# Perceiver cross attention on one core: K and V of each context chunk by one level of Strassen's product

## Chip, cores and metric

The kernel runs on one core of a Trainium2 chip. The metric is the device time in microseconds (us), the median of 3 runs. The core has the engines TensorE (PE; PEld is its weight load), VectorE (DVE), ScalarE (ACT), GpSimd (POOL) and SyncE (SP, which here only issues DMAs).

## What is computed

```python
# x: 1 x 256 x 512, ctx_1024: 1 x 25088 x 512, all float32
def _L0_xattn_ref(Q, K, V, Wq, bq, Wk, bk, Wv, bv):      # H = 16, DK = 64; reshaped to (B, -1, H, DK)
    ...
    q, k, v = proj(Q, Wq, bq), proj(K, Wk, bk), proj(V, Wv, bv)    # proj: x @ W.T + b
    scores = jnp.einsum('bhqd,bhkd->bhqk', q, k) / jnp.sqrt(jnp.float32(DK))
    attn = jax.nn.softmax(scores, axis=-1)
    out = jnp.einsum('bhqk,bhkd->bhqd', attn, v)
...
x = x + _L0_xattn_ref(_layernorm(x), ctx_1024, ctx_1024, Wq, bq, Wk, bk, Wv, bv)
x = x + _L0_attn_ref(_layernorm(x), w_in, kernel_offsets, kernel_amplitudes, kernel_sharpness)
x = x + _L0_ffn_ref(_layernorm(x), Wg, W1, W2, W3)       # 8 experts, top 2
```

The reshape to 16 heads of 64 takes two projected rows of 512 together: even rows carry heads 0 to 7, odd rows 8 to 15. So the kernel works with 8 heads of 64 columns (`NB = 8`) and two parities r (even query rows against even context rows, odd against odd).

## The kernel before

The context, 25088 rows of 512, comes in 49 chunks of 512 columns (`NCH = 49`, `CH = 512`), turned so that the 512 features lie on 4 x 128 partitions (`DT = 4`). Every product is made of float16 parts: a value is split into its rounded high half and the rest, the low half, and a product takes three matmuls, high x high, low x high, high x low (`THREE`). Each engine runs its own program; `cross_steps` runs `step(c, odd)` for c from -1 to 49 on all of them (c = -1, 0, 1 and the last ones written out, the others in a loop), and semaphores order the engines.

In step c:

- SP loads the context of chunk c + 3 (`load_chunk`, in `step` behind the transposes of group 0) and turns P (`turn_p`, a DMA transpose for the high and one for the low half, L239). w_in, for the stage behind, is loaded at the very start.
- ScalarE rounds the context of chunk c + 2 (`ctx_highs`, L355) and GpSimd subtracts to get its low half (`ctx_lows`, L306), in 4 pieces of 512 columns each.
- TensorE projects chunk c + 1 (`project`, L828): 8 units u, 4 for K (128 features of K by 512 columns of context) and 4 for V (128 context columns by 512 features of V), 12 matmuls of 512 columns each, into the 4 banks of `ps_proj` in turn. A unit waits until the unit of 4 before has been split (`proj_low`).
- ScalarE and VectorE split each unit's result into halves: `proj_highs` (L362 and L364), `proj_lows` (L573 and L576).
- For each of the 4 groups g (2 heads each) of chunk c TensorE makes the scores (L845, 12 matmuls into the two banks of `ps_s`), VectorE takes the maxima (L584 `cmax`, L591 `nmax`), ScalarE the exponentials (L390, four with their sums) and P's high half (L401), VectorE P's low half (L610). TensorE weighs V with the P of two groups earlier (L864, 24 matmuls, into `ps_o`).
- Once for each half chunk, VectorE takes the difference of the maxima (`dmax`, L604), ScalarE its exponential (`alpha`, L372), GpSimd rescales the sums `l_acc` and `o_acc` (`rescale`, L319, L321, L324) and VectorE adds `ps_o` to `o_acc` (L617).

On TensorE, the order for a group is scores, unit 2g, weighing, unit 2g + 1. On ScalarE it is: high half of unit 2g - 1, a context piece, exponentials, high half of unit 2g, P's high half. Behind the last chunk come a second attention over the 256 rows and the experts (L948, L971).

Of the kernel before, what the change touches and what calls it, by code (L numbers as in the profile page):

```python
# [69 lines left out]
def layer(nc, x, ctxt, wq, wk, wv, bv, cols, w_in, wg, w1, w2, w3, out):  # L70
    with ExitStack() as ctx:
# [95 lines left out]
        state_ready = sem("state_ready")  # L167
        ctx_high, ctx_low = sem("ctx_high"), sem("ctx_low")
        proj_done, proj_high, proj_low = sem("proj_done"), sem("proj_high"), sem("proj_low")
# [43 lines left out]
        def _(sp):  # L213
# [800 lines left out]
```

## Time and profile before

| | |
|---|---|
| median of 3 runs | 1722.85 us (1722.69 to 1724.3) |
| profiled execution: its time, its span | 1723.75 us, 1722.0 us |
| mean granted TensorE clock | 0.974 |
| busy, share of the span | PE 96%, PEld 54%, DVE 63%, ACT 64%, POOL 21% |
| first scores of chunk 0, last scores of chunk 48 start at | 50.55 us, 1344.51 us |
| DMA queues | 215.93 MB, busy 51.6% of 16 engines for the main queue |

The span goes from the first to the last instruction of one profiled execution. A row of the timeline is "start, duration, engine, line, operation, output <- inputs, shape, count", with the idle time before it and what ended that in brackets. Durations of instructions that follow each other on one engine can overlap by 0.1 us or so; the time from start to start is what one costs its queue. Matmul durations contain the way through the array.

### The profile page before, as it was taken

To read this page: it belongs to the slowest core of one execution; us is meant where nothing else is said; L and a number is where in the kernel's file an instruction comes from. 1 tells how busy PE (TensorE), PEld (TensorE's weight loads), DVE (VectorE), ACT (ScalarE), POOL (GpSimd) and SP (SyncE) were. 2 spreads that over 40 slices of the span, in tenths; PEclk is the share of its full clock that TensorE was granted. 3 is DMA by queue.
4 is the path that set the end of the run, shared out by engine and by line. 5 is a ranking of instruction groups with operands and counts; after the bars stand their busy time and mean duration, and the time that the engine had idled before them with its cause. 6 is when DMAs were issued, how large, how long until landed. Compare 5 with 4: busy or idle time off the path is not lost.

```text
span 1722.0 us, 38963 instructions
## 1 busy us (share of the span) xinstructions
PE 1661.5 (96%) x14196; PEld 930.2 (54%) x14196; DVE 1090.8 (63%) x1559; ACT 1095.7 (64%) x2775; POOL 365.8 (21%) x500
## 2 busy tenths in 40 slices
PE   6999999999999999999999999999999587999998
PEld 3455555555555555555555555555555365777776
DVE  4666666666666666666666666666666556676765
ACT  3676676766766667666676666666666435555554
POOL 3222222222222222222222222322222100000000
PEclk9999999999999999999999999999999775999999
DMA  6466554555545555455554655545554470465551
GB/s 239 83 127 124 108 122 103 128 122 110 122 100 131 119 112 123 97 134 113 114 126 97 133 106 120 128 97 130 106 122 83 81 251 1 148 214 189 207 195 50
DMA packets 442396, 215.93 MB, mean 125 GB/s; under 512 B 416736, under 2 KB 422880, under 8 KB 435568
## 3 DMA queue, kind: packets, MB, share of 16 engines
q1 hardware_dynamic: 442064, 215.07, 51.6%
q8 instruction: 29, 0.48, 0.1%
q10 hardware_dynamic: 288, 0.27, 0.1%
q14 instruction: 15, 0.12, 0.0%
HBM read 111.96 MB, written 0.56 MB: 65 GB/s over the span
## 4 chain that ended last, share of the span: by engine, by line
PE 94%; DVE 2%; ACT 1%; DMA 1%; issue 1%; POOL 0%; SPq 0%; DVEq 0%; ACTq 0%; POOLq 0%
PE ps_proj L828 60%; PE ps_proj L948 9%; PE ps_s L845 9%; PE ps_o L864 8%; PE ps_o L971 4%; PE ps_s L904 1%; PE ps_proj L884 1%; PE ps_proj L915 1%; DVE wsp L655 1%; DMA ctx_f<-ctxt_dram 1%; PE ps_o L891 0%; PE ps_o L807 0%; ACT prob L390 0%; POOL ctx_s L306 0%; DVE cmax L584 0%
## 5 line engine op out<-in xcount | busy, mean ns | idle before, releaser
L828 PE MATMUL ps_proj<-ctx_s,wk_s 128*128 128x512 f16 x2352 | 542.1, 381 | 9.4 <-POOL ctx_s L306 9.4
L828 PE MATMUL ps_proj<-wv_s,ctx_s 128*128 128x512 f16 x2352 | 540.2, 379 | 0.0
L390 ACT ACTIVATE prob<-ps_s,nmax 128x256 f32<-128x256 f32 x784 | 360.5, 471 | 231.5 <-DVE nmax L591 231.5
L306 POOL TENSOR_TENSOR ctx_s<-ctx_f,ctx_s 128x512 f16<-128x512 f32 x196 | 230.6, 1177 | 908.8 <-ACT ctx_s L355 908.8
L828 PEld LDWEIGHTS ps_proj<-ctx_s,wk_s 128*128 128x128 f16 x2352 | 216.2, 98 | 264.7 <-issue 23.9
L828 PEld LDWEIGHTS ps_proj<-wv_s,ctx_s 128*128 128x128 f16 x2352 | 215.4, 98 | 252.7 <-issue 20.3
L573 DVE SCALAR_TENSOR_TENSOR k_s<-ps_proj,bk_s,k_s 128x512 f16<-128x512 f32 x196 | 147.1, 751 | 222.7 <-ACT k_s L362 222.7
L610 DVE SCALAR_TENSOR_TENSOR p_s<-prob,p_s 128x1024 f16<-128x1024 f32 x196 | 240.2, 1226 | 55.1 <-ACT p_s L401 55.1
L584 DVE TENSOR_REDUCE cmax<-ps_s 128x4 f32<-128x1024 f32 x196 | 239.1, 1220 | 25.7 <-PE ps_s L845 25.6
L576 DVE TENSOR_TENSOR v_s<-ps_proj,v_s 128x512 f16<-128x512 f32 x196 | 134.5, 686 | 186.5 <-ACT v_s L364 186.5
L401 ACT ACTIVATE p_s<-prob 128x1024 f16<-128x1024 f32 x196 | 210.4, 1073 | 0.1
L864 PEld LDWEIGHTS ps_o<-v_s,pt_s 128*128 128x128 f16 x4704 | 165.4, 99 | 54.5 <-DMA pt_s<-p_s 8.4
L948 PE MATMUL ps_proj<-x_s,wsp 128*128 128x256 f16 x1536 | 179.9, 274 | 4.2 <-issue 3.2
L364 ACT ACTIVATE v_s<-ps_proj 128x512 f16<-128x512 f32 x196 | 117.9, 602 | 101.3 <-PE ps_proj L828 101.3
L864 PE MATMUL ps_o<-v_s,pt_s 128*128 128x64 f16 x4704 | 171.3, 194 | 8.1 <-DMA pt_s<-p_s 8.1
L845 PE MATMUL ps_s<-k_s,q_s 64*128 64x256 f16 x2352 | 163.6, 272 | 10.6 <-ACT prob L390 10.6
L948 PEld LDWEIGHTS ps_proj<-x_s,wsp 128*128 128x128 f16 x1536 | 151.0, 98 | 36.2 <-issue 3.5
L390 ACT ACTIVATION_READ_ACCUMULATOR prob<-ps_s,nmax 128x1 f32 x784 | 158.8, 203 | 0.0
L845 PEld LDWEIGHTS ps_s<-k_s,q_s 64*128 64x128 f16 x2352 | 99.3, 94 | 102.2 <-issue 87.7
L362 ACT ACTIVATE k_s<-ps_proj,bk_s 128x512 f16<-128x512 f32 x196 | 135.6, 692 | 10.2 <-PE ps_proj L828 6.9
L655 DVE SCALAR_TENSOR_TENSOR wsp<-wst,wsp 128x1024 f16<-128x1024 f32 x96 | 114.6, 1222 | 31.3 <-ACT wsp L428 31.3
L355 ACT ACTIVATE ctx_s<-ctx_f 128x512 f16<-128x512 f32 x196 | 121.3, 620 | 0.5 <-DMA ctx_f<-ctxt_dram 0.5
(118 smaller groups left out, 904.1 us busy)
## 6 DMA issues: line engine op xcount, KB each, us to landing
ctx_f<-ctxt_dram SPq DMA_DIRECT2D x49, 1024.0 KB, 5.1
wst<-w_dram SPq DMA_DIRECT2D x96, 512.0 KB, 4.2
pt_s<-p_s SPq DMA_TRANSPOSE x392, 3.2
w_in_sb<-w_in_dram SPq DMA_DIRECT2D x1, 3072.0 KB, 11.6
tisa<-tisa_scores SPq DMA_DIRECT2D x3, 1024.0 KB, 14.1
w_f<-wk_dram SPq DMA_DIRECT2D x1, 1024.0 KB, 7.9
w_f<-wv_dram SPq DMA_DIRECT2D x1, 1024.0 KB, 11.9
w_f<-wq_dram SPq DMA_DIRECT2D x1, 1024.0 KB, 13.6
```

The source lines that it names most:

```text
L306: pool.tensor_tensor(out=ctx_s[odd][1][:, t, :], in0=ctx_f[odd][:, t, :], in1=ctx_s[odd][0][:, t, :], op=ALU.subtract).then_inc(ctx_low, 1)
L362: act.activation(k_s[odd][0][:, g, :], ps, ACT.Identity, bias=bk_s[:, g:g + 1]).then_inc(proj_high, 1)
L390: ins = act.activation(prob[:, g % 2, (2 * b + r) * HC:(2 * b + r + 1) * HC], ps_s[:, b, r * HC:(r + 1) * HC], ACT.Exp, bias=nmax[odd][:, ...
L401: act.activation(p_s[:, g % 2, 0, :], prob[:, g % 2, :], ACT.Copy, scale=P_SCALE).then_inc(p_high, 1)
L573: dve.scalar_tensor_tensor(out=k_s[odd][1][:, g, :], in0=ps, scalar=bk_s[:, g:g + 1], in1=k_s[odd][0][:, g, :], op0=ALU.add, op1=ALU.subtr ...
L576: dve.tensor_tensor(v_s[odd][1][:, g - 4, :], ps, v_s[odd][0][:, g - 4, :], ALU.subtract).then_inc(proj_low, 1)
L584: dve.tensor_reduce(cmax[:, g % 2, :], ps_s[:, :, :].rearrange("p b (r k) -> p (b r) k", r=2), AX, ALU.max).then_inc(cmax_done, 1)
L610: dve.scalar_tensor_tensor(out=p_s[:, g % 2, 1, :], in0=prob[:, g % 2, :], scalar=P_SCALE, in1=p_s[:, g % 2, 0, :], op0=ALU.mult, op1=ALU. ...
L828: ins = pe.matmul(ps_proj[:, u % 4, :], lhsT, rhs, start=(t == 0 and n == 0), stop=(t == DT - 1 and n == 2))
L845: ins = pe.matmul(ps_s[:, head, r * HC:(r + 1) * HC], q_s[a][rows, g, r * P:(r + 1) * P], k_s[odd][b][rows, g, r * HC:(r + 1) * HC], start ...
L864: ins = pe.matmul(ps_o[:, vg // 2, col:col + DK], pt_s[:, vg, a, 4 * head + tile, :], v_s[vodd][b][:, tile, u * DK:(u + 1) * DK], start=(i ...
L948: ins = pe.matmul(ps_proj[:, u % 2, m * T:(m + 1) * T], wsp[a][:, (u // 2) % 2, m, col:col + P], x_s[b][:, t, :], start=(t == 0 and k == 0 ...
```

## The change

K and V of a chunk are each a product of two 512 x 512 matrices. Both are cut into 2 x 2 blocks of 256, and instead of the 8 block products there are 7 (Winograd's form of Strassen's product), of sums of blocks. Each block product is a unit of 12 matmuls of 256 columns. With A the weights and B the context:

- sums of the context, float32, on GpSimd (`ctx_sums`): T1 = B12 - B11, T3 = B22 - B12, T2 = B22 - T1, T4 = T2 - B21. `ctx_highs` rounds B11, B21 (with the layout of the tile, one instruction of 1024 elements), then B22 (512), T1 and T2, T3 and T4 (1024 each) on ScalarE, and `ctx_parts` subtracts on GpSimd in the same pieces. A step has two halves h; the sums and the first piece stand in half 0, the three others in half 1.
- sums of the weights, once at the start, on VectorE for K and on GpSimd for V.
- the block products M1 to M7 are added up in PSUM as far as possible: M1 and M2 in bank 0 (C11). ScalarE copies M1 to another bank (`seed`, with K's bias), M6 is added on top (U2); ScalarE copies M5 to SBUF (`copy_m5`), VectorE writes U4 = U2 + M5 to a third bank (`add_u4`); M7 goes on top of U2 (U3), VectorE writes C22 = U3 + M5 over M5 (`add_c22`); M3 goes on top of U4 (C12), M4 on top of U3 (C21).
- the 4 blocks are then split into halves as before (`block_highs`, `block_lows`). Half 0 of a step is K of the next chunk, half 1 its V.

The orders of all engines are new, and w_in's load moves from the start to the last but one step, since its tile now lies where the context's tiles were.

```diff
+        M1, M5, M6, M2, M7, M3, M4 = (0, 0, 0), (3, 3, 3), (4, 4, 1), (1, 1, 0), (5, 5, 1), (6, 2, 2), (2, 6, 1)
+        def bank(h, role):
+            return (0, (1, 2)[h], (2, 1)[h], 3)[role]
...
-            sp.dma_start(w_in_sb[:, :, :], w_in).then_inc(w_in_loaded, 16)
...
+                    if isinstance(c, int) and c == NCH - 2 and g == 0:
+                        sp.wait_ge(ctx_low, DT * NCH)
+                        sp.dma_start(w_in_sb[:, :, :], w_in).then_inc(w_in_loaded, 16)
...
+            def ctx_sums(k, odd):                                  # GpSimd
...
+                pool.wait_ge(ctx_loaded[odd], 8 * k + (16 - 8 * odd))
+                if after(k, -1):
+                    pool.wait_ge(ctx_low, DT * k)
+                pool.tensor_tensor(out=t1, in0=b12, in1=b11, op=ALU.subtract).then_inc(t_sum, 1)
+                pool.tensor_tensor(out=t3, in0=b22, in1=b12, op=ALU.subtract).then_inc(t_sum, 1)
+                pool.wait_ge(t_sum, 4 * k + 1)
+                pool.tensor_tensor(out=t2, in0=b22, in1=t1, op=ALU.subtract).then_inc(t_sum, 1)
+                pool.wait_ge(t_sum, 4 * k + 3)
+                pool.tensor_tensor(out=t4, in0=t2, in1=b21, op=ALU.subtract).then_inc(t_sum, 1)
+            def ctx_parts(k, odd, half):
+                high, low = ctx_s[odd]
+                if half == 0:
+                    ctx_sums(k, odd)
+                    if after(k, -2):
+                        pool.wait_ge(unit_done, 2 * UNITS * (k - 1))
+                    pool.wait_ge(t_sum, 4 * k + 4)
+                    pool.wait_ge(ctx_high, 2 * k + 1)
+                    pool.tensor_tensor(out=low[:, 0:2, :, :]..., in0=ctx_f[odd][:, :, 0:QUARTER], in1=high[:, 0:2, :, :]...,
+                                       op=ALU.subtract).then_inc(ctx_low, 1)
+                else:
+                    pool.wait_ge(ctx_high, 2 * k + 2)
+                    pool.tensor_tensor(out=low[:, 2, :, :], ...)
+                    for n in range(2):
+                        pool.wait_ge(t_high, 2 * k + n + 1)
+                        pool.tensor_tensor(out=low[:, 3 + 2 * n:5 + 2 * n, :, :], in0=t_f[:, 2 * n:2 * n + 2, :, :], ...)
...
             def step(c, odd):                                      # GpSimd
-                for g in range(NG):
+                for h in range(2):
                     if exists(c, 2):
-                        ctx_lows(c + 2, odd, (g,))
-                    if exists(c, -1) and g == 0:
+                        ctx_parts(c + 2, odd, h)
+                    if exists(c, -1) and h == 0:
                         rescale(c - 1, 1, 1 - odd)
-                    if exists(c, 0) and g == 2:
+                    if exists(c, 0) and h == 1:
                         rescale(c, 0, odd)
...
+            def seed(k, h):                                        # ScalarE
+                act.wait_ge(unit_done, UNITS * g + 1)
+                ...act.wait_ge(block_low, 4 * g - 1)
+                ...act.activation(b, a, ...)                        # K: two instructions of 256 with bias
+            def copy_m5(k, h):
+                act.wait_ge(unit_done, UNITS * g + 2)
+                ...act.wait_ge(c22_done, g)
+                act.activation(m5_f[:, :, :], half_bank(bank(h, 3)), ACT.Copy).then_inc(m5_done, 1)
...
             def step(c, odd):                                      # ScalarE
+                for h in range(2):
+                    block_highs(c + h, 1 - h, C21, ...); seed(c + 1, h); p_highs(*back(c, 2 * h, 1))
+                    alphas(...); copy_m5(c + 1, h); exps(c, 2 * h, odd); ctx_highs(c + 2, odd, h); p_highs(c, 2 * h)
+                    block_highs(c + 1, h, which, 1 - odd)           # which: C11, C22, C12
+                    exps(c, 2 * h + 1, odd)
...
+            def add_u4(k, h):                                      # VectorE
+                dve.wait_ge(unit_done, UNITS * g + 3)
+                dve.wait_ge(m5_done, g + 1)
+                ...dve.tensor_tensor(c_, b, m5_f[:, :, :], ALU.add).then_inc(u4_done, 1)
+            def add_c22(k, h):
+                dve.wait_ge(unit_done, UNITS * g + 5)
+                dve.tensor_tensor(half_bank(bank(h, 3)), half_bank(bank(h, 1)), m5_f[:, :, :], ALU.add).then_inc(c22_done, 1)
...
             def step(c, odd):                                      # VectorE
+                for h in range(2):
+                    block_lows(c + h, 1 - h, C21, ...); maxima(c, 2 * h, odd); p_lows(*back(c, 2 * h, 1))
+                    add_u4(c + 1, h); add_o(c - 1, h); p_lows(c, 2 * h); add_c22(c + 1, h)
+                    maxima(c, 2 * h + 1, odd); step_max(c, h, odd)  # step_max: dmax
+                    block_lows(c + 1, h, which, 1 - odd)            # which: C11, C22, C12
...
+            def unit(k, odd, h, m):                                # TensorE; g = 2 * k + h
+                if m == M1:
+                    if h == 0 and not first:
+                        pe.wait_ge(ctx_low, DT * (k + 1))
+                    ...pe.wait_ge(block_low, 4 * g - 3)
+                elif m == M5:
+                    ...pe.wait_ge(block_low, 4 * g - 2)
+                elif m == M6:
+                    pe.wait_ge(seeded, g + 1)
+                elif m == M7:
+                    pe.wait_ge(u4_done, g + 1)
+                elif m == M4:
+                    pe.wait_ge(c22_done, g + 1)
+                for sub in range(2):
+                    for t in range(2):
+                        for i, (a, b) in enumerate(THREE):
+                            ...
+                            ins = pe.matmul(ps_proj[:, bank(h, role), sub * QUARTER:(sub + 1) * QUARTER], lhsT, rhs, ...)
...
             def step(c, odd):                                      # TensorE
+                for h in range(2):
+                    for half, (before, between, behind) in ((0, (M1,), (M5, M6), (M2, M7)), (1, (), (M3,), (M4,))):
+                        g = 2 * h + half
+                        units(*before); scores(c, g, odd); units(*between)
+                        weigh(*back(c, g, PV_LAG)); units(*behind)
```

Where two or three calls stand in one line here, or a condition is left out, the order is that of the program.

## Rows read from the trace of the kernel before

**Rows 1.** The page, the chain that ended last: its shares by line

```profile
PE ps_proj L828 60%; PE ps_proj L948 9%; PE ps_s L845 9%; PE ps_o L864 8%; PE ps_o L971 4%; PE ps_s L904 1%; PE ps_proj L884 1%; PE ps_proj L915 1%; DVE wsp L655 1%; DMA ctx_f<-ctxt_dram 1%; PE ps_o L891 0%; PE ps_o L807 0%; ACT prob L390 0%; POOL ctx_s L306 0%; DVE cmax L584 0%
```

**Rows 2.** Busy time of each engine in a stretch, first to last scores

```profile
core 0: us, PE busy (x) PEld busy (x) DVE busy (x) ACT busy (x) POOL busy (x), PEclk, DMA share, GB/s
50.55:1344.51 1293.96, 1293.96 (x11473) 664.24 (x11474) 821.33 (x1149) 887.27 (x2395) 345.73 (x473) 1.00 0.54 115
```

**Rows 3.** Timeline, TensorE, a quarter of a chunk

```profile
700.89 2.75 PE L828 MATMUL ps_proj<-ctx_s,wk_s 128*128 128x512 f16 x12
...
703.58 0.83 PE L845 MATMUL ps_s<-k_s,q_s 64*128 64x256 f16 x12
...
704.34 2.76 PE L828 MATMUL ps_proj<-ctx_s,wk_s 128*128 128x512 f16 x12
...
706.94 0.86 PE L864 MATMUL ps_o<-v_s,pt_s 128*128 128x64 f16 x24
...
707.64 2.75 PE L828 MATMUL ps_proj<-ctx_s,wk_s 128*128 128x512 f16 x12
```

**Rows 4.** Timeline, TensorE, in the experts

```profile
1562.07 2.78 PE L948 MATMUL ps_proj<-x_s,wsp 128*128 128x256 f16 x24
1564.69 1.46 PE L971 MATMUL ps_o<-wsp,hh_s 128*128 128x512 f16 x6
```

**Rows 5.** Timeline, GpSimd: a small and two 512-element instructions

```profile
700.29 0.20 POOL L319 TENSOR_TENSOR l_acc<-l_acc,alpha 128x8 f32<-128x8 f32 x1 [1.01 <-ACT alpha L372]
...
700.46 1.04 POOL L321 TENSOR_TENSOR o_acc<-o_acc,alpha 128x512 f32<-128x512 f32 x1
...
725.11 1.15 POOL L306 TENSOR_TENSOR ctx_s<-ctx_f,ctx_s 128x512 f16<-128x512 f32 x1 [5.59 <-ACT ctx_s L355]
```

**Rows 6.** Timeline, ScalarE

```profile
709.25 1.07 ACT L401 ACTIVATE p_s<-prob 128x1024 f16<-128x1024 f32 x1
...
710.20 0.22 ACT L372 ACTIVATE alpha<-dmax 128x8 f32<-128x8 f32 x1
...
717.17 0.60 ACT L364 ACTIVATE v_s<-ps_proj 128x512 f16<-128x512 f32 x1 [0.79 <-PE ps_proj L828]
...
717.67 0.62 ACT L355 ACTIVATE ctx_s<-ctx_f 128x512 f16<-128x512 f32 x1
...
719.61 0.47 ACT L390 ACTIVATE prob<-ps_s,nmax 128x256 f32<-128x256 f32 x1 [1.32 <-DVE nmax L591]
...
721.42 0.61 ACT L364 ACTIVATE v_s<-ps_proj 128x512 f16<-128x512 f32 x1
```

**Rows 7.** Timeline, VectorE

```profile
703.68 1.23 DVE L610 SCALAR_TENSOR_TENSOR p_s<-prob,p_s 128x1024 f16<-128x1024 f32 x1 [0.19 <-ACT p_s L401]
...
704.82 0.68 DVE L617 TENSOR_TENSOR o_acc<-o_acc,ps_o 128x512 f32<-128x512 f32 x1
...
705.42 1.22 DVE L584 TENSOR_REDUCE cmax<-ps_s 128x4 f32<-128x1024 f32 x1
...
706.67 0.16 DVE L591 SCALAR_TENSOR_TENSOR nmax<-cmax,nmax 128x4 f32<-128x4 f32 x1
...
706.78 0.75 DVE L573 SCALAR_TENSOR_TENSOR k_s<-ps_proj,bk_s,k_s 128x512 f16<-128x512 f32 x1
```

**Rows 8.** Timeline, a split on VectorE and the scores that wait for it

```profile
55.69 0.75 DVE L573 SCALAR_TENSOR_TENSOR k_s<-ps_proj,bk_s,k_s 128x512 f16<-128x512 f32 x1 [1.97 <-ACT k_s L362]
...
56.60 0.83 PE L845 MATMUL ps_s<-k_s,q_s 64*128 64x256 f16 x12
```

**Rows 9.** Timeline, VectorE and GpSimd at the same time

```profile
24.09 2.29 DVE L549 SCALAR_TENSOR_TENSOR wv_s<-w_f,wv_s 128x2048 f16<-128x2048 f32 x1 [2.21 <-ACT wv_s L413]
...
24.73 2.67 POOL L306 TENSOR_TENSOR ctx_s<-ctx_f,ctx_s 128x512 f16<-128x512 f32 x1 [5.97 <-ACT ctx_s L355]
...
726.05 0.23 DVE L591 SCALAR_TENSOR_TENSOR nmax<-cmax,nmax 128x4 f32<-128x4 f32 x1
```

**Rows 10.** The page, DMA issues: the load of w_in

```profile
w_in_sb<-w_in_dram SPq DMA_DIRECT2D x1, 3072.0 KB, 11.6
```

**Rows 11.** Busy time of each engine in a stretch of the last chunk

```profile
1350.00:1355.00 5.00, 1.61 (x34) 1.24 (x29) 3.29 (x5) 1.78 (x6) 0.00 (x0) 0.58 0.57 107
```

More of the change, by code:

```diff
@@ L528, in _ @@
+            weight_sums(0)
+            for n in range(4):
+                weight_low(0, n)
+                first_low(n)
             turned(0)
             dve.wait_ge(small_loaded, 32)
[L530 removed]
+            link(dve.tensor_scalar(bk_s[:, :], bk_sb, W_SCALE, None, ALU.mult))
+            dve.tensor_tensor(bk_d[:, :], bk_s[:, 0:2], bk_s[:, 2:4], ALU.subtract).then_inc(bias_ready, 1)
             for r in range(2):
@@ L629, in step @@
-                    if isinstance(c, int) and c == -1 and g == 1:
+                        p_lows(c, 2 * h)
+                    if exists(c, 1):
+                        add_c22(c + 1, h)
+                    if exists(c, 0):
+                        maxima(c, 2 * h + 1, odd)
+                        step_max(c, h, odd)
+                    if exists(c, 1):
+                        for which in (C11, C22, C12):
+                            block_lows(c + 1, h, which, 1 - odd)
+                    if isinstance(c, int) and c == -1 and h == 1:
@@ L790, in _ @@
             pe.wait_ge(ident_ready, 1)
+            for n in (1, 2):
+                for t in range(DT):
+                    pe.matmul(ps_proj[:, n, t * P:(t + 1) * P], ident[:, :], ident[:, :], start=(t == 0), stop=(t == DT - 1),
+                              skip_group_check=True)
             turn(0)
@@ new lines, in scores @@
+            def scores(c, g, odd):
+                if g == 0:
+                    pe.wait_ge(block_low, 8 * c + 4)
+                if isinstance(c, int) and c == 0 and g == 0:
+                    pe.wait_ge(q_ready, 1)
+                if g >= 1 or after(c, -1):
+                    pe.wait_ge(exp_done, NG * c + g)
+                for r in range(2):
+                    for n, (a, b) in enumerate(THREE):
+                        for head in range(2):
+                            rows = slice(DK * head, DK * head + DK)
+                            ins = pe.matmul(ps_s[:, head, r * HC:(r + 1) * HC], q_s[a][rows, g, r * P:(r + 1) * P],
+                                            k_s[odd][b][rows, g, r * HC:(r + 1) * HC], start=(n == 0), stop=(n == 2))
+                ins.then_inc(s_done, 1)
@@ new lines, in step, with units @@
+            def step(c, odd):
+                for h in range(2):
+                    def units(*which):
+                        for m in which:
+                            if exists(c, 1):
+                                unit(c + 1, 1 - odd, h, m)
+                    for half, before, between, behind in ((0, (M1,), (M5, M6), (M2, M7)), (1, (), (M3,), (M4,))):
+                        g = 2 * h + half
+                        units(*before)
+                        if exists(c, 0):
+                            scores(c, g, odd)
+                        units(*between)
+                        vc, vg = back(c, g, PV_LAG)
+                        if exists(vc, 0):
+                            weigh(vc, vg, odd if g >= PV_LAG else 1 - odd)
+                        units(*behind)
+                    if isinstance(c, int) and c == -1 and h == 0:
+                        project_q()
+                    if isinstance(c, int) and c == -1 and h == 1:
```

459 lines of the change are left out of this document (286 added, 173 removed).

## The prediction

> **What bounds the kernel now.** I read the chain that ended last first: 60% of it is the projection line L828 on TensorE [rows 1]. The table by stretches then shows that from the first scores (50.55 us) to the last (1344.51) TensorE is busy all the time, at full clock: 1293.96 us for 48 steps, 26.96 us a chunk, with 17 to 18.5 us a chunk of VectorE and ScalarE work beside it, 7.2 of GpSimd [rows 2]. So a chunk costs what TensorE issues. The timeline takes a quarter of a chunk apart: a unit of 12 matmuls of 512 columns takes 2.69 us up to the scores behind it and 2.60 up to the weighing (PV) behind it, scores 0.76, weighing 0.70; that is 6.75, four times 27.0 [rows 3]. The reader is to see that no start there lies behind a gap.
>
> **TensorE after.** 14 units of 12 matmuls of 256 columns replace 8 of 12 of 512. The expert stage has the same form (128x128 weights, 256 columns, a weight load each): 24 in 2.62 us, 109 ns each, so the weight loads stay hidden there and a unit is 1.31 us [rows 4]. A half chunk is 7 x 1.31 + 2 x (0.76 + 0.70) + 2 x 0.09 (the switch to scores, 2.69 - 2.60) = 12.27 us, a chunk 24.54, 2.42 less than now. That is the most that the change can give: 48 x 2.42 = 116 us.
>
> **What is added.** ScalarE a chunk: context highs of 3584 elements in place of 2048 (three of 1024 at 0.95, one of 512 at 0.50, by the time from one start to the next), two seeds, two copies of M5: from 18.5 busy to about 21.5. VectorE: two add_u4, two add_c22 at about 0.60: from 17.1 to about 20. GpSimd: four sums and 3584 elements of lows. Its 512-element instruction takes 1.16 and an 8-element one 0.20, so 1.9 ns an element and 2.13 us for 1024 [rows 5]; sums 4 x 1.1 (between the rows of 1.04 and 1.16), lows 3 x 2.13 + 1.16, rescaling 2.9: 14.9 us, twice that of now. None is above 24.54, so no engine's sum binds; what counts is the loop through the queues.
>
> **The loop.** C11 of the half before must be split before M1 may overwrite bank 0 (block_low), and VectorE's order puts that split behind both maxima. Walk one half from the start of M1, taking start to start from the rows. Scores at 1.40, M5 at 2.16, its result at 2.16 + 1.31 + 0.16 = 3.63 (0.16: 2.78 less 2.62, [rows 4]). ScalarE: copy_m5 from 3.67, 0.50 to 4.17; four exponentials 1.81 to 5.98 (719.61 to 721.42); context highs, 0.95 in half 0 to 6.93, 0.50 + 2 x 0.95 in half 1 to 8.38; P high, 1.07 to its end [rows 6]. VectorE: P low from 8.04 or 9.49, 1.14 to the next start, 9.18 or 10.63; add_c22 0.60, 9.78 or 11.23; cmax 1.25, 11.03 or 12.48; nmax and dmax 0.11 each, 11.25 or 12.70; C11 low: V 0.75 as the k_s row, K two of 256, together 0.94 (VectorE's 1024 less 512 give 0.94 ns an element, so 0.51 each, 0.08 of it overlapped), 12.19 or 13.45 [rows 7]. VectorE to TensorE costs 0.16 (56.44 to 56.60) [rows 8]. M1 again at 12.35 or 13.61: 25.96 us a chunk. The scores' own way (scores' end 2.23, cmax, nmax at 3.62) is done before copy_m5 is, and what stands ahead of copy_m5 on ScalarE (C21 high, seed, P high of the group before, alpha: 2.3 us in all, from M1's result at 1.55 without the first) ends by 3.4. So this loop alone, with no disturbance, already eats 1.42 of the 2.42 us. Half 0 fits TensorE's 12.27; half 1 doesn't, since all the sums' highs stand in it.
> What is queued beside: M7 waits for add_u4 (ready about 6.1, wanted 6.79); M4 for add_c22 (9.94 in half 0 against 10.96; in half 1 0.4 late, which M1's own wait covers); the P transposes land long before they are weighed. None comes last.
> No row has ScalarE or VectorE writing PSUM. The nearest rows are the same sizes written to SBUF. Below, the write is free against those and the loop is as above; above, I let it cost half a 512-element instruction more, 0.3, which puts 0.6 a chunk on the loop through add_c22 (copy_m5 writes SBUF). I take the lower end, since the rows with PSUM as a source show no surcharge (0.60 from PSUM and 0.62 from SBUF on ScalarE, [rows 6]), and keep the 0.6 for the range.
>
> **The port.** P low reads two SBUF tensors, and so does nmax. In this trace such an instruction and a GpSimd one exclude each other. GpSimd's subtraction at 24.73 began inside VectorE's wv_s split (24.09 to 26.38) and took 2.67 in place of 1.16: it ended at 27.40, so ran from 26.24, 0.14 before the other's end. The other way, nmax at 726.05 took 0.23 in place of 0.16 and ended 0.02 after GpSimd's instruction did (725.11 + 1.15) [rows 5, 9]. VectorE's splits that read PSUM and one SBUF tensor are not touched. Now GpSimd's short instructions never meet P low in the steady state. After the change they must: the context high of 1024 stands directly ahead of P high on ScalarE, so GpSimd starts its 2.13 us low at 5.98 + 1.07 + 0.08 = 7.13, lets the port go at 9.12, and P low, ready at 8.04, waits 1.08. In half 1 the second low runs 7.80 to 9.93 (port free 9.79): P low waits 0.30; the third runs from 10.88 to 13.01, nmax (12.78) waits 0.09, dmax behind the small rescaling op 0.1. Rescaling ends 0.2 into the next half, the four sums run to 4.6, and nmax of half 0, at 3.62, meets the last of them: between 0 and 0.48 on the exponentials, I take 0.15. Sum 1.72 us a chunk: 13.58 + 14.10 = 27.68. Bounds: no wait at all, and, if each of four P lows met the middle of a long low, 4 x 1.1 = 4.4, of which only two lie on the loop, so 2.2.
> The rule behind it is in the Trainium skill, "SBUF — State Buffer", section "Who interferes with whom": VectorE with two SBUF inputs and a GpSimd instruction that reads SBUF exclude each other, and whoever starts first keeps the shared pair for its whole instruction. The rows agree but for the 0.14 us; by the rule to the letter the waits would be 0.14 longer three times a chunk, 28.1 in place of 27.7, some 20 us more in all.
> The page "GPSIMD Engine Reference", section "Elementwise — side-by-side cycle accounting", has 4497 ns for 2048 elements of a two-input add, 2.2 ns an element. The row gives 1.9; by the page a low of 1024 would be 2.25, an estimate, and P low's wait 1.2 in place of 1.08.
>
> **Ends.** Start: K's weights now need sums and eight splits on VectorE (about 9 us, in turn with 8.8 us of GpSimd sums), ahead of the turned x and so of Q; TensorE has 3 us less to do there. I take 0, bounds -5 and +8. w_in's load moves to step 47 behind the last context lows and into SP's queue ahead of P transposes; it needs 11.6 us to land [rows 10] and its user stands behind the last chunk, but a transpose behind it may land late: 0 to 12, I take 3. Behind the last chunk nothing changes.
> Sum against the profiled execution (span 1722.0, time 1723.75, 0.9 above the median of 1722.85): 48 x (27.68 - 26.96) = 34.6, + 3 = 38: 1760.5 on the median. I say 1760, own range 1733 to 1790 (0.5 us a chunk either way, and the ends).
>
> **Rivals.** (A) 0.59: as above.
> (B) 0.29, other side: the loop without the port's waits. It speaks for it that they depend on who comes first: if GpSimd's lows come earlier than ScalarE's P high by more than I think, or are short, P low passes. 25.96: 48 x -1.00 + 3 = -45, 1678. It decides from a sum of waits under 1.0 us a chunk. Against it: the context high and P high are neighbours in one queue, so the meeting in half 0 isn't chance.
> (C) 0.05: TensorE stays the bound, 24.54, 1610 with the 3. It needs both the port and the loop to be wrong by 3 us.
> (D) 0.07: TensorE's clock. It now has no gaps; after, it idles some 3 us a chunk in pieces of 0.5 to 1.3. The trace shows the clock granted at 0.58 in 1350 to 1355, where TensorE had only 1.61 us of work in 5 [rows 11]; in the 48 steps it is never below 1.00 [rows 2]. If one 5 us stretch a chunk ran at half clock, 4.3 us of work would take as much again: 48 x (0.72 + 4.3) + 3 = +244, 1967. Against it: 24.5 us of work in 27.7 are far more than 1.61 in 5.
>
> Within 0.2% (3.4 us, about what a measurement of this kernel can tell from no change) needs the waits to come to 1.0 exactly: 0.05. Faster: B and C, less B's edge, 0.32. Slower: A and D, less A's edge, 0.63. The range 1670 to 1800 takes in A and B with PSUM's 0.6 us on top of A; outside lie C, D and 0.07 of tails.
>
> **What would show it.** Unit matmuls at 109 ns a start, 1.31 a unit, right or the first term is wrong. TensorE idle before M1 (and M4 in half 1), released by VectorE, about 3 us a chunk. P low's mean above 1.23 by 0.3 or more, nmax's above 0.19: A; both as now: B, with the chunk at 26.0. GpSimd's 1024-element low at 2.1, busy some 15 us a chunk. A granted clock of 1.00 from 60 to 1340 excludes D. The prediction fails if the loop runs through something that I put beside it, a late transpose or M7, or if the port is given up in the middle of an instruction.

## The result, and the profile after

The changed kernel takes 1759.7 us (median of 4 runs, 1756.63 to 1760.42) against 1722.96 (4 runs): ratio 1.0208, 95% interval 1.0191 to 1.0226. It is slower by 37 us, where 37 were forecast (1760). The sum came out because its terms were off in opposite directions by 17 and 18 us; the sections below show where.

One thing has to be set right in the text above: 1344.51 us is not where the last scores of chunk 48 start, but the first ones of them, the end of step 47 (the last scores of that chunk start at 1361.57). The 48 steps and the 26.96 us a chunk of [rows 2] are counted from the right instants.

The page after, busy time and the chain that ended last, by line:

```profile
PE 1581.0 (90%) x17740; PEld 1278.4 (73%) x17740; DVE 1311.5 (75%) x1868; ACT 1264.4 (72%) x3075; POOL 884.1 (50%) x696
...
PE ps_proj L1096 14%; ACT prob L519 10%; DVE cmax L775 9%; PE ps_proj L1231 9%; ACT p_s L530 6%; ACT ctx_s L445 4%; PE ps_s L1113 4%; PE ps_o L1254 4%; DVE ps_proj L823 4%; DVE nmax L782 2%; DVE v_s L797 2%; DVE k_s L800 2%; DVE p_s L788 2%; PE ps_s L1187 1%; PE ps_proj L1167 1%
```

TensorE is busy for 80 us less than before (1661.5), but the chain no longer runs along its projections (60% in [rows 1], 14% here): it goes in turn through the exponentials, the maxima, P high and the context highs. The same split of the span as in [rows 2], first scores of chunk 0 and first scores of chunk 48, in the kernel after:

```profile
core 0: us, PE busy (x) PEld busy (x) DVE busy (x) ACT busy (x) POOL busy (x), PEclk, DMA share, GB/s
68.41:1382.96 1314.55, 1208.41 (x14917) 999.63 (x14917) 1018.22 (x1436) 1046.06 (x2681) 840.87 (x657) 1.00 0.47 116
0.00:68.41 68.41, 38.53 (x240) 30.39 (x242) 48.34 (x62) 25.39 (x35) 37.11 (x30) 1.00 0.28 105
1382.96:1757.60 374.64, 334.08 (x2585) 248.37 (x2584) 244.92 (x370) 192.91 (x359) 6.09 (x9) 0.89 0.45 152
```

The span grew by 35.6 us: 17.9 at the start (68.41 against 50.55), 20.6 in the 48 steps (1314.55 against 1293.96), 2.9 less behind them. TensorE works 25.2 us in a chunk of 27.4; its granted clock in the 48 steps is 1.00 on average.

Half 1 of a step, from one M1 to the next (timeline; 709.61 is M1 of V, 723.56 M1 of the next K):

```profile
709.61 1.48 PE L1096 MATMUL ps_proj<-wv_s,ctx_s 128*128 128x256 f16 x12 [0.86 <-DVE k_s L800]
...
713.31 0.60 ACT L484 ACTIVATE m_f<-ps_proj 128x512 f32<-128x512 f32 x1 [0.46 <-PE ps_proj L1096]
...
713.80 0.47 ACT L519 ACTIVATE prob<-ps_s,nmax 128x256 f32<-128x256 f32 x1
...
715.60 0.65 ACT L442 ACTIVATE ctx_s<-ctx_f 128x512 f16<-128x512 f32 x1
716.12 2.02 ACT L445 ACTIVATE ctx_s<-t_f 128x1024 f16<-128x1024 f32 x2
...
717.45 5.20 POOL L376 TENSOR_TENSOR ctx_s<-t_f,ctx_s 128x1024 f16<-128x1024 f32 x2
...
718.01 1.07 ACT L530 ACTIVATE p_s<-prob 128x1024 f16<-128x1024 f32 x1
...
719.12 1.54 DVE L788 SCALAR_TENSOR_TENSOR p_s<-prob,p_s 128x1024 f16<-128x1024 f32 x1 [3.13 <-ACT p_s L530]
...
720.59 0.68 DVE L823 TENSOR_TENSOR ps_proj<-ps_proj,m_f 128x512 f32<-128x512 f32 x1
721.19 1.21 DVE L775 TENSOR_REDUCE cmax<-ps_s 128x4 f32<-128x1024 f32 x1
...
722.43 0.24 DVE L782 SCALAR_TENSOR_TENSOR nmax<-cmax,nmax 128x4 f32<-128x4 f32 x1
...
722.70 0.17 DVE L832 TENSOR_TENSOR dmax<-nmax 128x8 f32<-128x8 f32 x1
...
722.81 1.89 DVE L797 TENSOR_TENSOR v_s<-ps_proj,v_s 128x512 f16<-128x512 f32 x3
...
723.56 1.49 PE L1096 MATMUL ps_proj<-ctx_s,wk_s 128*128 128x256 f16 x12 [0.74 <-DVE v_s L797]
```

Counted from 709.61, copy_m5 starts at 3.70 (3.67 in the prediction), the exponentials at 4.19 (4.17), the context highs at 5.99 (5.98), P high at 8.40 (8.38), P low at 9.51 (9.49) and takes 0.33 us longer than its 1.21 (0.30), add_c22 starts at 10.98 (10.93), C11's low at 13.20, M1 at 13.95 (14.10). TensorE stands for 0.74 before this M1, for 0.86 before V's M1 and, released by C22 (L823), for 0.55 before M4.

The place in half 0 where P low meets GpSimd's long low, and the end of that half (its M1 of K started at 696.20):

```profile
696.20 1.48 PE L1096 MATMUL ps_proj<-ctx_s,wk_s 128*128 128x256 f16 x12 [0.74 <-DVE v_s L797]
...
702.25 1.07 ACT L439 ACTIVATE ctx_s<-ctx_f 128x1024 f16<-128x1024 f32 x1
703.19 1.07 ACT L530 ACTIVATE p_s<-prob 128x1024 f16<-128x1024 f32 x1
703.39 2.13 POOL L366 TENSOR_TENSOR ctx_s<-ctx_f,ctx_s 128x1024 f16<-128x1024 f32 x1 [0.80 <-ACT ctx_s L439]
...
704.29 2.31 DVE L788 SCALAR_TENSOR_TENSOR p_s<-prob,p_s 128x1024 f16<-128x1024 f32 x1 [1.46 <-ACT p_s L530]
...
705.48 1.19 POOL L403 TENSOR_TENSOR l_acc<-l_acc,alpha 128x8 f32<-128x8 f32 x1
...
708.68 0.88 DVE L800 SCALAR_TENSOR_TENSOR k_s<-ps_proj,bk_s,k_s 128x256 f16<-128x256 f32 x2
```

P low starts 0.03 after P high's end and takes 2.31 us: 1.10 of them are the wait. It ends at 706.60, its own 1.21 earlier is 705.39, 0.13 before GpSimd's instruction ends at 705.52. GpSimd then waits in its turn: its next instruction, 8 elements, takes 1.19 us for the usual 0.20.

The start (timeline; L568 is the exponential of the relative position scores, L473 the seed):

```profile
36.12 0.63 ACT L568 ACTIVATE tisa_e<-tisa_e 128x512 f32<-128x512 f32 x1 [5.89 <-DVE tisa_e L746]
...
37.84 0.80 ACT L473 ACTIVATE ps_proj<-ps_proj,bk_s 128x256 f32<-128x256 f32 x2
...
38.69 8.03 PE L1096 MATMUL ps_proj<-ctx_s,wk_s 128*128 128x256 f16 x60 [15.19 <-ACT ps_proj L473]
```

TensorE had M1 of chunk 0 at 16.37 and M5 at 20.78, and then stood for 15.2 us: the seed that M6 adds to is queued on ScalarE behind two exponentials whose arguments VectorE computes only after eight splits. Those splits are slow themselves. Two of them, and a sum of GpSimd's beside them:

```profile
11.70 2.31 DVE L699 SCALAR_TENSOR_TENSOR wk_s<-w_f,wk_s 128x1024 f16<-128x1024 f32 x1
...
12.89 2.25 POOL L350 TENSOR_TENSOR t_f<-ctx_f 128x512 f32<-128x512 f32 x1
...
13.94 2.28 DVE L717 TENSOR_TENSOR ctx_s<-ctx_f,ctx_s 128x1024 f16<-128x1024 f32 x1
```

A split of 1024 takes 1.22 us where nothing is in its way (L699 at 37.46), a sum of 512 takes 1.27: here each waits for the other's end in turn. The eight splits take 16.7 us, from 11.70 to 28.39.

### The profile page after: what moved, and what is told of

Read it like the earlier page. It is cut to its first block, busy times and chain, and to the rows that moved or that the text cites. A ratio compares the mean times of both kernels' runs of the same rounds, so it can differ in the third digit from the quotient of the medians.

```text
span 1757.6 us, 47409 instructions
## 1 busy us (share of the span) xinstructions
PE 1581.0 (90%) x17740; PEld 1278.4 (73%) x17740; DVE 1311.5 (75%) x1868; ACT 1264.4 (72%) x3075; POOL 884.1 (50%) x696
## 4 chain that ended last, share of the span: by engine, by line
PE 36%; DVE 24%; ACT 21%; issue 16%; DMA 1%; DVEq 1%; ACTq 0%; POOL 0%; SPq 0%
PE ps_proj L1096 14%; ACT prob L519 10%; DVE cmax L775 9%; PE ps_proj L1231 9%; ACT p_s L530 6%; ACT ctx_s L445 4%; PE ps_s L1113 4%; PE ps_o L1254 4%; DVE ps_proj L823 4%; DVE nmax L782 2%; DVE v_s L797 2%; DVE k_s L800 2%; DVE p_s L788 2%; PE ps_s L1187 1%; PE ps_proj L1167 1%
## 5 line engine op out<-in xcount | busy, mean ns | idle before, releaser
L1096 PE MATMUL ps_proj<-wv_s,ctx_s 128*128 128x256 f16 x4116 | 491.9, 273 | 66.1 <-DVE k_s L800 40.5
L1096 PE MATMUL ps_proj<-ctx_s,wk_s 128*128 128x256 f16 x4116 | 494.6, 274 | 62.6 <-DVE v_s L797 35.3
L1096 PEld LDWEIGHTS ps_proj<-wv_s,ctx_s 128*128 128x128 f16 x4116 | 384.2, 98 | 147.0 <-DVE k_s L800 53.6
L1096 PEld LDWEIGHTS ps_proj<-ctx_s,wk_s 128*128 128x128 f16 x4116 | 385.2, 98 | 142.3 <-DVE v_s L797 43.0
L788 DVE SCALAR_TENSOR_TENSOR p_s<-prob,p_s 128x1024 f16<-128x1024 f32 x196 | 305.1, 1557 | 224.6 <-ACT p_s L530 224.6
L372 POOL TENSOR_TENSOR ctx_s<-ctx_f,ctx_s 128x512 f16<-128x512 f32 x48 | 55.6, 1157 | 415.9 <-ACT ctx_s L442 415.9
L376 POOL TENSOR_TENSOR ctx_s<-t_f,ctx_s 128x1024 f16<-128x1024 f32 x96 | 248.6, 2613 | 0.0
L1131 PE MATMUL ps_o<-v_s,pt_s 128*128 128x64 f16 x4704 | 172.6, 194 | 11.7 <-DMA pt_s<-p_s 11.7
L500 ACT ACTIVATE k_s<-ps_proj 128x512 f16<-128x512 f32 x147 | 83.2, 599 | 110.2 <-DVE ps_proj L823 108.7
L797 DVE TENSOR_TENSOR v_s<-ps_proj,v_s 128x512 f16<-128x512 f32 x196 | 126.2, 685 | 27.5 <-ACT v_s L495 27.4
L366 POOL TENSOR_TENSOR ctx_s<-ctx_f,ctx_s 128x1024 f16<-128x1024 f32 x48 | 103.3, 2152 | 49.6 <-ACT ctx_s L439 49.6
## 6 DMA issues: line engine op xcount, KB each, us to landing
tisa<-tisa_scores SPq DMA_DIRECT2D x3, 1024.0 KB, 14.4
```

Of the source, the lines that this page charges most:

```text
L376: pool.tensor_tensor(out=low[:, 3 + 2 * n:5 + 2 * n, :, :], in0=t_f[:, 2 * n:2 * n + 2, :, :], in1=high[:, 3 + 2 * n:5 + 2 * n, :, :], op= ...
L788: dve.scalar_tensor_tensor(out=p_s[:, g % 2, 1, :], in0=prob[:, g % 2, :], scalar=P_SCALE, in1=p_s[:, g % 2, 0, :], op0=ALU.mult, op1=ALU. ...
L797: ins = dve.tensor_tensor(out_v(1, odd, i, j), ps, out_v(0, odd, i, j), ALU.subtract)
L1096: ins = pe.matmul(ps_proj[:, bank(h, role), sub * QUARTER:(sub + 1) * QUARTER], lhsT, rhs, start=(fresh and sub == 0 and t == 0 and i == 0 ...
L1131: ins = pe.matmul(ps_o[:, vg // 2, col:col + DK], pt_s[:, vg, a, 4 * head + tile, :], v_s[vodd][b][:, tile, u * DK:(u + 1) * DK], start=(i ...
```

## The experiments

All are edits of the changed kernel. Ratios are against the kernel before, run on the same chip in the same rounds (1722.8 to 1723.2 us there). A chunk means the time from one M1 of K to the next. What was asked: is it the port, the queue's order, or a full engine that keeps the chunk from TensorE's 24.54 us; and what is the start made of.

**Context highs behind P high on ScalarE.**

```diff
-                    if exists(c, 2):
-                        ctx_highs(c + 2, odd, h)
                     if exists(c, 0):
                         p_highs(c, 2 * h)
+                    if exists(c, 2):
+                        ctx_highs(c + 2, odd, h)
```

> Changed: on ScalarE the context highs of a half stand behind P high of the half's first group instead of ahead of it. Theory (the queue's loop: exponentials, context highs, P high, P low, add_c22, cmax, C11 low, M1): the highs (0.95 us in half 0, 2.40 in half 1) leave the loop and so do the two meetings at the port; half 0 falls to TensorE's 12.3 us. In half 1 the next limit is GpSimd: its three lows now start after 7 us, with P low among them end at about 13.5, and M1 of the next chunk waits for all four (ctx_low): 13.6. A chunk about 25.9, 48 x 1.5 = 72 less, about 1688 us. Rival (the port alone is the cost, the highs themselves are hidden): also 25.9, but with no wait of TensorE for GpSimd; the next run tells them apart.

Measured: 1754.75 us, ratio 1.0181 (1.0164 to 1.0198), 5 us less than the changed kernel. Both theories had 1688 and missed by 67 us. The timeline of half 1:

```profile
717.52 4.21 POOL L376 TENSOR_TENSOR ctx_s<-t_f,ctx_s 128x1024 f16<-128x1024 f32 x2
...
718.34 1.33 DVE L782 SCALAR_TENSOR_TENSOR nmax<-cmax,nmax 128x4 f32<-128x4 f32 x1
...
719.70 2.05 DVE L832 TENSOR_TENSOR dmax<-nmax 128x8 f32<-128x8 f32 x1
...
722.40 1.48 PE L1096 MATMUL ps_proj<-ctx_s,wk_s 128*128 128x256 f16 x12 [1.95 <-DVE v_s L797]
```

P low no longer waits (its mean is 1.220 us in this run), and half 0 is down to TensorE's 12.3. But the two lows of GpSimd now lie where VectorE takes nmax and dmax: 4 and 8 elements a partition, two SBUF inputs. nmax waits for the first low to end, the second starts, and dmax waits for that one too. C11's split and M1 stand behind dmax: half 1 is 14.4 us. A chunk with M1 as here takes 26.73 us, 0.63 less than the 27.36 of the changed kernel. But in some chunks TensorE's clock falls too. The same run, M1 of three chunks:

```profile
830.95 2.59 PE L1096 MATMUL ps_proj<-ctx_s,wk_s 128*128 128x256 f16 x12 [1.95 <-DVE v_s L797]
...
859.30 1.48 PE L1096 MATMUL ps_proj<-ctx_s,wk_s 128*128 128x256 f16 x12 [1.95 <-DVE v_s L797]
886.03 1.48 PE L1096 MATMUL ps_proj<-ctx_s,wk_s 128*128 128x256 f16 x12 [1.95 <-DVE v_s L797]
```

The first of these units takes 2.59 us for the usual 1.48, and its chunk takes 28.35 us, the next one 26.73. The granted clock in this unit, and over the 48 steps:

```profile
831.10:834.50 3.40, 3.40 (x22) 2.15 (x22) 1.58 (x3) 0.84 (x3) 3.40 (x5) 0.51 0.00 0
68.83:1379.83 1311.00, 1215.30 (x14917) 1009.23 (x14918) 1098.21 (x1436) 1054.72 (x2681) 760.99 (x657) 0.98 0.47 116
```

So this is the lower level, 1.2 GHz, right behind 1.95 us of idle time. It comes in 18 of the 48 chunks, the same idle piece in all of them. A chunk is therefore 27.31 on average and not 26.73, which is 28 us over the steps: the moved line saved 30 us, and the clock took nearly all of it back.

**The same, and M1 waits for three of the four context lows, M7 for the fourth.**

```diff
                 if m == M1:
                     if h == 0 and not first:
-                        pe.wait_ge(ctx_low, DT * (k + 1))
+                        pe.wait_ge(ctx_low, DT * k + 3)
...
                 elif m == M7:
+                    if h == 0 and not first:
+                        pe.wait_ge(ctx_low, DT * (k + 1))
                     pe.wait_ge(u4_done, g + 1)
```

> Changed: as the run before, and M1 waits only for the first three of the chunk's four lows, M7 for the fourth (M1, M5, M6 and M2 don't read T3 and T4). Theory (the queue's loop): nothing but TensorE's own 24.54 us is left, with up to 0.5 of small waits; 24.6 to 25.0 a chunk, 48 x 2.6 = 125 less, about 1635 us, which is 5% under the kernel before the change. Rival (the port alone): 25.9 a chunk, about 1688. Rival (ScalarE or GpSimd is full): 26 or more, with their busy share above 90%.

Measured: 1754.58 us, ratio 1.0176 (1.0159 to 1.0193): no difference to the run before, since M1 stands behind dmax, not behind the low; its wait is still 1.95 us and still ended by the split:

```profile
720.25 2.42 PE L1098 MATMUL ps_proj<-ctx_s,wk_s 128*128 128x256 f16 x12 [1.95 <-DVE v_s L797]
```

None of the three theories had this. What was wrong was that I had looked for the long instructions of VectorE in meetings at the port, not for the short ones.

**dmax behind the splits of C11, C22 and C12**, on top of the two edits before:

```diff
                         maxima(c, 2 * h + 1, odd)
-                        step_max(c, h, odd)
                     if exists(c, 1):
                         for which in (C11, C22, C12):
                             block_lows(c + 1, h, which, 1 - odd)
+                    if exists(c, 0):
+                        step_max(c, h, odd)
```

> Changed: the context highs behind P high in both halves, M1 waits for three of the four lows and M7 for the fourth, and VectorE takes dmax behind the splits of C11, C22 and C12 instead of ahead of them. Theory (in the earlier run of this order dmax, waiting 2.05 us for the port, held M1 up): half 1 falls from 14.4 to 12.5, the clock stays at 1.00 since TensorE's idle piece of 1.95 us is gone, a chunk 24.7 to 25.2, 48 x 2.4 = 115 less than the changed kernel, about 1645 us. Rival (nmax, which waits 1.3 us and releases the exponentials, binds as well): half 1 at 13.5, 1690.

Measured: 1649.81 us, ratio 0.9569 (0.9553 to 0.9585). Two instructions a chunk of 0.16 us each, moved behind three splits, are worth 105 us. Not all of it is the wait: some 27 us are the clock, whose drops ended with the idle piece (a chunk was 27.30 on average in the run before, 26.73 where the clock stayed). Half 1 in its timeline, and P low over the whole run (min, median, max in ns):

```profile
717.22 1.32 DVE L782 SCALAR_TENSOR_TENSOR nmax<-cmax,nmax 128x4 f32<-128x4 f32 x1
...
718.46 1.87 DVE L797 TENSOR_TENSOR v_s<-ps_proj,v_s 128x512 f16<-128x512 f32 x3
...
719.20 1.49 PE L1099 MATMUL ps_proj<-ctx_s,wk_s 128*128 128x256 f16 x12
...
720.26 0.37 DVE L832 TENSOR_TENSOR dmax<-nmax 128x8 f32<-128x8 f32 x1
```
```profile
L788 DVE SCALAR_TENSOR_TENSOR p_s<-prob,p_s x196: 1211/1226/2373, 77.2 to 1297.0; 128x1024 f16<-128x1024 f32 x196
```

M1 starts with no idle time. nmax still waits 1.2 us for the port, and P low's mean is now 1.73 (about half of them wait 1.1 us), more than the 1.56 of the changed kernel: there is more waiting at the port than before the edits, and the kernel is 110 us faster, because none of it lies on the way to an M1. A chunk is 25.0 us, 12.7 for half 0 and 12.3 for half 1, 0.5 over TensorE's own. Most of the rest is a wait at the port that reaches TensorE by another way, through add_u4 (L813) to M7:

```profile
698.07 2.37 DVE L788 SCALAR_TENSOR_TENSOR p_s<-prob,p_s 128x1024 f16<-128x1024 f32 x1
...
701.38 1.47 PE L1099 MATMUL ps_proj<-ctx_s,wk_s 128*128 128x256 f16 x12 [0.19 <-DVE ps_proj L813]
```

**The same without the relaxed wait of M1.**

> Changed: the context highs behind P high and dmax last, but M1 waits for all four lows of its chunk, as in the changed kernel. Theory (GpSimd's last low of 1024 ends 1.1 to 1.4 us after TensorE could start M1): half 1 grows from 12.3 to about 13.6, a chunk from 25.0 to 26.2, 1650 + 55 = about 1705 us. Rival (the wait for the last low lies beside VectorE's split of C11, as in the runs where dmax stood ahead): 1650.

Measured: 1701.49 us, ratio 0.9876 (0.9860 to 0.9893), as the theory says. The wait that made no difference while dmax was ahead of it is worth 52 us now:

```profile
721.99 1.48 PE L1097 MATMUL ps_proj<-ctx_s,wk_s 128*128 128x256 f16 x12 [1.40 <-POOL ctx_s L376]
748.24 1.48 PE L1097 MATMUL ps_proj<-ctx_s,wk_s 128*128 128x256 f16 x12 [1.42 <-POOL ctx_s L376]
```

**Context high behind P high in half 0 only**, nothing else:

```diff
-                    if exists(c, 2):
+                    if exists(c, 2) and h == 1:
                         ctx_highs(c + 2, odd, h)
                     if exists(c, 0):
                         p_highs(c, 2 * h)
+                    if exists(c, 2) and h == 0:
+                        ctx_highs(c + 2, odd, h)
```

> Changed: ScalarE's context high stands behind P high in half 0 only. In the run that moved both, half 0 fell to 12.3 us, half 1 rose from 13.95 to 14.4, since the 8-element nmax and dmax waited up to 1.3 and 2.0 us for GpSimd's lows. Theory (each half's loop by itself): half 0 at 12.3, half 1 as in the changed kernel, 13.95: 26.25 a chunk, 48 x 1.14 = 55 less, about 1705 us. Rival (shorter half 0 shifts the wait to half 1, GpSimd's order being late by as much): 27 or more.

Measured: 1702.98 us, ratio 0.9891 (0.9872 to 0.9910). M1 of K of two chunks, whose releaser and idle time are those of the changed kernel:

```profile
696.73 1.48 PE L1098 MATMUL ps_proj<-ctx_s,wk_s 128*128 128x256 f16 x12 [0.74 <-DVE v_s L799]
...
722.96 1.48 PE L1098 MATMUL ps_proj<-ctx_s,wk_s 128*128 128x256 f16 x12 [0.74 <-DVE v_s L799]
```

26.23 us a chunk, 26.25 expected: the halves are loops by themselves and add up. One line moved turns the kernel that is 2.1% slower than the one before the change into one that is 1.1% faster. It takes the context high and the wait at the port off the loop of half 0 together, so it doesn't tell how much each of them cost.

**GpSimd's lows of 1024 elements as two of 512**, everything else as in the changed kernel:

```diff
-                    pool.tensor_tensor(out=low[:, 0:2, :, :]..., in0=ctx_f[odd][:, :, 0:QUARTER], ...)
+                    for b in range(2):
+                        ins = pool.tensor_tensor(out=low[:, b, :, :], in0=ctx_f[odd][:, 2 * b:2 * b + 2, 0:QUARTER], ...)
...
-                        pool.tensor_tensor(out=low[:, 3 + 2 * n:5 + 2 * n, :, :], ...)
+                        for i in (2 * n, 2 * n + 1):
+                            ins = pool.tensor_tensor(out=low[:, 3 + i, :, :], in0=t_f[:, i, :, :], ...)
```

> Changed: only GpSimd's three context lows of 1024 elements a chunk, each as two of 512. Nothing is moved and GpSimd has slightly more to do. Theory (VectorE waits for the port until GpSimd's instruction ends): P low of half 0 meets a piece that ends 0.1 us later instead of one that ends 1.1 later, so its mean falls from 1.557 us to below 1.35, half 0 from 13.44 to about 12.4, half 1 stays near 13.9: a chunk about 26.3, 48 x 1.1 = 53 less, about 1707 us. Rival (the two share the port's rate, or the wait has another cause): P low as long as before, 1760.

Measured: 1738.8 us, ratio 1.0086 (1.0069 to 1.0103): 21 us less, 53 expected. Half 0 in its timeline:

```profile
720.89 3.25 POOL L367 TENSOR_TENSOR ctx_s<-ctx_f,ctx_s 128x512 f16<-128x512 f32 x2 [0.81 <-ACT ctx_s L441]
...
721.79 1.33 DVE L790 SCALAR_TENSOR_TENSOR p_s<-prob,p_s 128x1024 f16<-128x1024 f32 x1 [1.47 <-ACT p_s L532]
```

P low waits 0.12 us in place of 1.10: it goes between the two pieces. This is the port alone, with no order changed, and shows that the wait lasts as long as the GpSimd instruction in its way. But GpSimd's second piece is put off by it, so its rescaling comes later and meets nmax (0.43 in place of 0.16), and in half 1 the two waits grew too: 26.93 us a chunk, 0.43 less than 27.36.

**The start reordered**: the bias is scaled first; the arguments of the relative position scores and V's weight lows come on VectorE behind the K blocks of chunk 0 (step -1, half 1); the two exponentials come on ScalarE in the same place.

```diff
-            for g in range(2):
-                act.wait_ge(tisa_arg, g + 1)
-                act.activation(tisa_e[:, g, :], tisa_e[:, g, :], ACT.Exp).then_inc(tisa_exp, 1)
             cross_steps(act, step)
...
+                    if isinstance(c, int) and c == -1 and h == 1:
+                        for g in range(2):
+                            act.wait_ge(tisa_arg, g + 1)
+                            act.activation(tisa_e[:, g, :], tisa_e[:, g, :], ACT.Exp).then_inc(tisa_exp, 1)
                     if exists(c, 1):
                         seed(c + 1, h)
```

> Changed: only the start. The bias is scaled first; the arguments of the relative position scores, and V's weight lows, come on VectorE behind the first K blocks, and their exponentials on ScalarE behind the seed and the copy of M5 of chunk 0's K. Theory: the first scores come 17.9 us later than in the kernel before because TensorE waits 15.2 us for the seed, which stands on ScalarE behind two exponentials that wait for VectorE's splits; they come 8 to 14 us earlier now, the steps unchanged: about 1749 us. Rival (the time goes into the weights' sums and splits themselves, about 9 us of VectorE in turn with GpSimd): no more than 4 us earlier, 1756 or more.

Measured: 1749.69 us, ratio 1.0161 (1.0144 to 1.0178), 10 us less as expected, but not where expected. The first scores come at 62.44, 6.0 earlier, between the two theories. M6 of chunk 0:

```profile
29.34 9.65 PE L1102 MATMUL ps_proj<-ctx_s,wk_s 128*128 128x256 f16 x60 [6.18 <-ACT ps_proj L473]
```

The seed is 9.3 us earlier and still keeps TensorE 6.2 us, now behind V's weight highs, whose sums GpSimd makes; Q and V then don't start as much earlier. Another 4.5 us come from step 47, where w_in's load met the transposes differently (the scores of chunk 48 started at 1372.47 in place of 1382.96). The wait for P there, in the changed kernel and in this one:

```profile
1379.22 1.31 PE L1131 MATMUL ps_o<-v_s,pt_s 128*128 128x64 f16 x24 [3.40 <-DMA pt_s<-p_s]
```
```profile
1370.36 0.87 PE L1137 MATMUL ps_o<-v_s,pt_s 128*128 128x64 f16 x24 [1.08 <-DMA pt_s<-p_s]
```

**Everything together** (highs, M1 and M7, dmax, pieces of 512, start), **the same without the pieces**, and **w_in's load behind the last transposes of the last chunk** on top of that.

> Changed: all of the edits so far: context highs behind P high, M1 and M7 waiting for what they read, dmax last, the lows in pieces of 512, the start reordered. Theory: TensorE's own 24.54 us a chunk with at most 0.3 of waits, the start 10 us shorter: 1760 - 48 x 2.6 - 10 = about 1625 us, 5 to 6% under the kernel before the change. Rival (another engine's queue is the next bound): 25.5 a chunk or more, 1660 and up.

> Changed: the context highs behind P high, M1 and M7 waiting for what they read, dmax last (1649.8 us) and the start reordered, which gave 10.0 us by itself. Theory (start and steps add up, and it was the pieces of 512 that made the kernel with everything slower: each piece lets P low or nmax in and is itself put off): 1640 us. Rival (the new start shifts the steps into a worse order): 1650 or more.

> Changed: as the run before, and w_in is loaded behind the last P transposes of the last chunk instead of in the last but one step. Theory (the load delays the transposes queued behind it: TensorE waits 3.4 us and falls to half clock): 4 to 6 us less, 1635. Rival (w_in lands 12.9 us after its issue and then comes too late for the projections that read it): no gain or some us more.

Measured: 1660.86 us, ratio 0.9639 (0.9623 to 0.9655); 1641.9, ratio 0.9530 (0.9514 to 0.9546); 1641.31, ratio 0.9525 (0.9509 to 0.9541). The pieces, a gain where the port was on the loop through M1, cost 19 us where it is not: a chunk is 25.45 us in place of 25.02, and TensorE stands 0.55 before M7 of K, released by add_u4, in place of 0.19. The start gives 8 of its 10 us here. Moving w_in gives nothing that can be told: the scores of chunk 48 start 4.1 us earlier (1261.69 in place of 1265.82), but w_in lands after its user is ready, and the experts' weights behind it later too:

```profile
1298.16 16.53 PE L1177 MATMUL ps_proj<-xnT,w_in_sb 128*128 128x256 f32 x64 [1.19 <-DMA w_in_sb<-w_in_dram]
```

So the 7 products do pay: the kernel with the context highs behind P high, M1 and M7 waiting for what they read, dmax last and the start reordered takes 1641.9 us, 4.7% less than before the change and 6.7% less than as it was made.

## Why the prediction came out

- **TensorE's term** was right: a unit takes 1.31 us, a half chunk at best 12.3 (half 1 in the run with dmax last), and 24.54 us a chunk is what the best versions come near (25.0).
- **The loop** was right, hop by hop to 0.05 us in half 1, up to C11's low. That no single engine is full, and that the order of the queues with the waits in them loses the 2.4 us, was shown by edits of order and of waits only: 26.23 a chunk with one line moved, 25.0 with all. How the loss divides, 1.42 for the order and 1.72 for the port by the prediction's sum, stands on the walk alone; no run has the old order without the port.
- **The port** was right in place and size: P low waits 1.10 in half 0 (1.08 forecast) and 0.33 in half 1 (0.30), nmax 0.08 (0.09); only dmax, 0.1 forecast, didn't wait (0.17). The measured wait of half 0 ends 0.13 us before GpSimd's instruction does. By the rule of the Trainium skill, "SBUF — State Buffer", section "Who interferes with whom", to the letter, it would have lasted to the instruction's end, 1.22 in the prediction's sum. The run with pieces of 512 shows the cause. The 1024-element low took 2.13 us (L366), as worked out from the rows. From the 2.2 ns an element of the Trainium skill, "GPSIMD Engine Reference", section "Elementwise — side-by-side cycle accounting", the estimate was 2.25.
- **The signs**: P low's mean is 1.56 (1.53 or more was asked for), nmax's 0.26 (above 0.19). TensorE stands for 2.15 us a chunk, where about 3 was said. GpSimd is busy 17.5 us a chunk and not 15, since it waits at the port as well: the two lows of 1024 in half 1 take 5.20 us together in place of 4.26.
- **The sum a chunk** was 27.68, measured 27.36 (13.41 and 13.95 for 13.58 and 14.10). The difference is the last link of each half. C11's low starts where the sum had it, 12.48 behind M1 in half 0 and 13.20 in half 1 (12.48 and 13.19). From its start to the next M1 it is 0.93 and 0.75 us, where 1.10 and 0.91 were forecast: the lows of C11 took 0.88 and 0.69 and not 0.94 and 0.75, and M1 starts about 0.05 behind the split and not 0.16. In half 0 the 0.15 for nmax was not paid (it waited 0.3 us for the sums, but copy_m5 ended later still), and small hops made up for it. GpSimd's sums took 1.27 (1.1 forecast), the last of them 2.2 beside P low; GpSimd still stood 0.80 us before its low, so this cost nothing more.
- **The steps** were to cost 34.6 us and w_in's load in step 47 another 3, together 37.6; measured are 20.6.
- **The start was the failed term**: "I take 0, bounds -5 and +8". It was 17.9, outside its own bounds. I had written down the work of VectorE and GpSimd there, 9 us in turn with 8.8, and put it at nothing; the splits and sums did run in turn, from 11.7 to 28.4. And I had not walked ScalarE's queue, where the seed, which is new, stands behind two old exponentials. The part of the 17.9 that the reordered start undid was 6.0 us. In that run the seed still comes behind the splits and sums; how the other 12 us divide was not measured.
- **w_in**: 3 us, bounds 0 to 12. The wait of 3.4 us in step 47 is there. Step 47, which has no context to prepare, took 28.5 us from scores to scores, and 24.55 in the run with the start reordered, where the load met the transposes otherwise: some 4 us.
- **Behind the last chunk** 2.9 us were gained, forecast 0. The cause is open.
- **Rivals**: (B) falls, the waits at the port are there in each chunk. (C) falls for this kernel; the edits come within 0.5 us of it. (D) falls here: the granted clock is 1.00 in the steps, with idle pieces of 0.5 to 0.9 us. In the first two experiments, with 1.95 us at a piece, it came true in 18 of 48 chunks.

The total of 1760 was therefore right to a microsecond by luck: the steps with w_in were 17 us too dear and the start 18 too cheap, and the tail gave back 3. The direction and the mechanism of the steps don't hang on it, since they alone lose 20.6 us.

## What to carry over

When an engine's work is cut by an eighth, walk the loop that comes next, through each in-order queue it passes, and look what else stands in those queues between two links: here context highs and an 8-element difference stood there, and moving them, with M1 waiting only for what it reads, was worth 110 us without a single instruction less. All three were needed: the first two edits together gave 5 us, and without the relaxed wait 52 of the 110 are lost. An instruction's length alone doesn't say what it costs when it shares a port: the 0.16 us dmax cost 2 us, and it was cheap to move. Walk the start in the same way as the steady state, one queue after the other; summing work is not enough there.

## What the runs showed of the hardware

- VectorE with two SBUF inputs against GpSimd reading SBUF: a 4- or 8-element instruction waits for the end of a 2.13 us one like a large one (1.33 and 2.05 us measured), GpSimd's 8-element one waits for VectorE's in the same way (1.19 us), and when the wait of VectorE's is over, GpSimd's next instruction is in again before VectorE's next, so that two short ones in a row can pay twice. VectorE's instructions with one input in PSUM kept 0.68 us beside it.
- TensorE's granted clock fell to 0.5 (1.2 GHz) behind idle pieces of 1.95 us in 18 of 48 chunks, and a unit then took 2.59 us for the usual 1.48; the mean over the steps was 0.98. With pieces of 0.55 to 0.86 us, and with one of 1.40 a chunk, it was 1.00 over the steps.
- ScalarE and VectorE write PSUM at no surcharge: the seed of 512 took 0.58 us (V), add_c22 0.68 us; the same sizes to SBUF took 0.60 and 0.68.
